# Gated cross-attention block with feed-forward on one core: the first four loads over two queues, and the gates' product after the first scores

### Which function is being tuned?

```python
q = layernorm(x)                                    # (8, 128, 512)
sim = softmax(ctx @ q^T * 128**-0.5, axis=1)       # ctx is key and value
x = x + tanh(g_xattn[0]) * einsum('ncd,nds->ncs', sim, ctx)
h = layernorm(x)
shared = relu(h @ up_w)**2 @ down_w                 # 512 -> 1024 -> 512
route = sum(top_2(h @ gate_w))                      # 8 experts
routed = ((h @ fc1_w) @ expert_w * route) @ fc2_w   # 512 -> 256 -> 256 -> 512
x = x + tanh(g_ffn[0]) * (layernorm(shared + routed) * gamma + beta)
```

### What does the change do?

The four first loads (x and ctx of batches 0 and 1) are each cut into rows 0 to 63, issued by SyncE, and rows 64 to 127, issued by ScalarE. SyncE's order is x, ctx, x, ctx as before. ScalarE issues its halves ahead of the two loads of the gates. Each of the four semaphores then gets 32 instead of 16 from group 0, and the waits count that. `spread_gates` moves behind the first `scores`, and ScalarE's tanh behind its copy of the second turned ctx.

```diff
+        def load_rows(engine, a, to, src, loaded):
+            rows = slice(a * P // 2, (a + 1) * P // 2)
+            engine.dma_start(to[rows], src[rows]).then_inc(loaded, 16)
...
-            load_x(0, 0)
-            load_ctx(0, 0)
-            load_x(0, 1)
-            load_ctx(0, 1)
+            for b in range(PAIR):
+                load_rows(sp, 0, xs[:, b, :], x[b], x_loaded[b])
+                load_rows(sp, 0, ctx[:, b, :], ctx_in[b], ctx_loaded[b])
...
-                pe.wait_ge(ctx_loaded[b], 16 * (n + 1))
+                pe.wait_ge(ctx_loaded[b], 16 * (n + 2))
...
-                pe.wait_ge(x_loaded[b], 16)
+                pe.wait_ge(x_loaded[b], 32)
...
             transpose_ctx(0, 0)
             transpose_q(0, 0)
-            spread_gates()
             transpose_ctx(0, 1)
             scores(0, 0)
+            spread_gates()
             transpose_q(0, 1)
...
-                act.wait_ge(ctx_loaded[b], 16 * (n + 1))
+                act.wait_ge(ctx_loaded[b], 16 * (n + 2))
...
+            for b in range(PAIR):
+                load_rows(act, 1, xs[:, b, :], x[b], x_loaded[b])
+                load_rows(act, 1, ctx[:, b, :], ctx_in[b], ctx_loaded[b])
             for g_at, g_in in enumerate((g_xattn, g_ffn)):
                 act.dma_start(gates_row[:, g_at:g_at + 1], ...).then_inc(gates_loaded, 16)
             ctxT_part(0, 0)
             qT_part(0, 0)
+            ctxT_part(0, 1)
             act.wait_ge(gates_spread, 1)
             act.activation(gates[:], lat_bank[:, 0:2], ACT.Tanh).then_inc(tanh_ready, 1)
-            ctxT_part(0, 1)
             exponentials(0, 0)
...
-                wait_apart(dve, x_loaded[b], 16 * (n + 1))
+                wait_apart(dve, x_loaded[b], 16 * (n + 2))
```

### What does the profiler show before the change?

The page is one execution under the profiler, slowest core; times in us unless marked ns, Lnnn a source line. Parts: engine busy times, 40 slices in busy tenths (PEclk is TensorE's granted clock), DMA queues, the critical chain, the costliest instruction groups (busy, mean ns, idle before and its releaser), DMA issues.

```text
span 161.4 us, 2873 instructions
## 1 busy us (share of the span) xinstructions
PE 150.4 (93%) x984; PEld 136.1 (84%) x984; DVE 88.8 (55%) x216; ACT 66.6 (41%) x125; POOL 56.7 (35%) x65
## 2 busy tenths in 40 slices
PE   7997899999999999999999999999999967999970
PEld 7863699998888999998888999988889957988960
DVE  1578686447777574265875863286776312031714
ACT  3367699955402078562020387631020571140000
POOL 1136999999559118000162163001441000000101
PEclk9999999999999999999999999999999998799997
DMA  5999996842000133200000110000001100000101
GB/s 164 300 363 356 361 325 220 130 128 71 2 0 0 69 130 130 65 4 0 2 2 33 48 49 0 0 0 0 0 0 69 65 0 0 0 4 0 39 26 65
DMA packets 9230, 13.00 MB, mean 81 GB/s; under 512 B 1156, under 2 KB 4740, under 8 KB 9220
## 3 DMA queue, kind: packets, MB, share of 16 engines
q1 hardware_dynamic: 8688, 12.34, 23.1%
q0 software_dynamic: 528, 0.52, 2.2%
q10 hardware_dynamic: 4, 0.00, 0.0%
HBM read 10.24 MB, written 2.10 MB: 76 GB/s over the span
## 4 chain that ended last, share of the span: by engine, by line
PE 87%; DVE 4%; DMA 3%; issue 1%; ACT 1%; POOL 1%; SPq 1%; DVEq 0%; POOLq 0%
PE down_bank L394 12%; PE down_bank L392 12%; PE down_bank L393 12%; PE up_bank L392 8%; PE up_bank L394 7%; PE up_bank L393 7%; PE lat_bank L392 5%; PE lat_bank L394 5%; PE lat_bank L393 5%; PE down_bank L431 5%; DMA ctx<-in_ctx_dram 3%; PE ctx_bank L399 3%; PE tok_bank L399 2%; PE latT_bank L542 1%; PE ctx_bank L394 1%
## 5 line engine op out<-in xcount | busy, mean ns | idle before, releaser
L392 PE MATMUL up_bank<-hT_hi,up_hi 128*128 128x256 f32 x96 | 28.5, 296 | 0.0
L394 PE MATMUL up_bank<-hT_hi,up_lo 128*128 128x256 f32 x96 | 27.8, 290 | 0.0
L393 PE MATMUL up_bank<-hT_lo,up_hi 128*128 128x256 f32 x96 | 27.8, 290 | 0.0
L392 PE MATMUL down_bank<-down_hi,act_hi 128*128 128x512 f32 (+1 forms) x72 | 27.8, 386 | 0.0
L394 PE MATMUL down_bank<-down_hi,act_lo 128*128 128x512 f32 (+1 forms) x72 | 26.6, 369 | 0.0
L393 PE MATMUL down_bank<-down_lo,act_hi 128*128 128x512 f32 (+1 forms) x72 | 26.4, 367 | 0.0
L1082 POOL TENSOR_TENSOR rstd_x<-rstd_x,neg_half 128x1 f32<-128x1 f32 x16 | 10.0, 660 | 42.2 <-DVE rstd_x L838 36.1
L1082 POOL TENSOR_TENSOR rstd_y<-rstd_y,neg_half 128x1 f32<-128x1 f32 x8 | 4.4, 548 | 47.0 <-DVE rstd_y L838 40.6
L392 PEld LDWEIGHTS up_bank<-hT_hi,up_hi 128*128 128x128 f32 x96 | 19.1, 199 | 0.6 <-DVE hT_lo L827 0.5
L393 PEld LDWEIGHTS up_bank<-hT_lo,up_hi 128*128 128x128 f32 x96 | 19.1, 199 | 0.1
L394 PEld LDWEIGHTS up_bank<-hT_hi,up_lo 128*128 128x128 f32 x96 | 19.1, 198 | 0.0
(11 more groups left out here) (132 smaller groups left out, 345.1 us busy)
## 6 DMA issues: line engine op xcount, KB each, us to landing
xs<-in_x_dram SPq DMA_DIRECT2D x8, 256.0 KB, 4.0
ctx<-in_ctx_dram SPq DMA_DIRECT2D x8, 256.0 KB, 2.8
raw<-in_L_ffn_up_w_dram SPq DMA_DIRECT2D x4, 512.0 KB, 8.3
raw<-in_L_ffn_down_w_dram SPq DMA_DIRECT2D x4, 512.0 KB, 4.8
out_dram<-xs SPq DMA_DIRECT2D x7, 256.0 KB, 2.0
raw<-in_L_ffn_fc_w_dram SPq DMA_DIRECT2D x2, 512.0 KB, 7.8
fc_lo<-raw POOLq DMA_DIRECT2D x1, 512.0 KB, 5.6
raw_expert<-in_L_ffn_expert_w_dram SPq DMA_DIRECT2D x1, 256.0 KB, 5.5
```

The lines of the kernel that those rows point to most:

```text
L392: pe.matmul(to, a_hi, b_hi, start=begins, stop=False)
L393: pe.matmul(to, a_hi, b_lo, start=False, stop=False)
L394: mm = pe.matmul(to, a_lo, b_hi, start=False, stop=ends)
```

### How long did it take before?

| | |
|---|---|
| median of 3 runs | 161.54 us |
| the profiled execution, its own time | 163.25 us |
| its span in the profile | 161.4 us |
| TensorE matmul busy | 150.4 us (93%) |
| VectorE, ScalarE, GpSimd busy | 88.8, 66.6, 56.7 us |
| DMA | 13.00 MB, mean 81 GB/s |
| chain that ended last | PE 87%, DVE 4%, DMA 3% |

### Faster or slower?

Slower: a run takes 2.6% more time than it did.

The changed kernel is slower: 166.28 us (median of 4 runs, 165.58 to 166.87) against 161.58 us (4 runs, 161.1 to 163.1); the ratio is 1.0261, 95% interval 1.021 to 1.0313. The predicted time was 160.9 us, between 160.1 and 161.9. Ratios are estimated from undisturbed runs alone while medians hold all runs, so a ratio need not be the quotient of two medians.

What follows compares the result with a forecast made beforehand. The prediction took TensorE to bound the kernel after about 20 us and the second ctx load to bound the start. Taking 0.6 of a possible 0.70 us gave 161.5 - 0.6 = 160.9 us, 8 in 10 between 160.1 and 161.9.

Steps and rivals of the forecast that it cites:

- What bounds the start, the landing of the second ctx: Start: the second ctx load, issued at 2.14, lands 4.90 us later; its transposes (7.08 to 7.74) and the first scores follow.
- the first scores gain at most 0.70 us, of which 0.6 are taken: Start: scores could move from 7.74 to 7.04, when the first turned q's copy is ready; 0.6 us was taken off 161.5.
- the split loads land earlier: First four loads: same bytes over the same 16 engines, second x and ctx 0.5 to 1 us earlier, first pair hardly earlier.
- the transposes and scores take what they took before: TensorE's start: second ctx's transposes, 7.08 to 7.74, would fit in the wait for the copy; no slower pace was counted.
- the gates' product leaves a wait and adds nothing: Ahead of the second copy: the gates' product (0.38 us at 6.33) and tanh leave the same wait, adding nothing to 0.70.
- GpSimd's subtraction of fc2 lets only 0.51 us pass: GpSimd: low part of fc2 ends 13.81, inverse root starts 14.32; 0.51 us passes freely, more only if the subtraction moves.
- The strongest way to the other side: Start: gates land after the first scores, TensorE stands at the spreading product, halves land no earlier; about 162.3 us.

### Why was the prediction wrong?

The main cause of the loss is that each of the four first loads was cut into two of 64 rows, which brought the data later and not earlier. Such a half takes about 0.60 us to issue where the whole load of 128 rows took 0.42, so the last part of the second ctx is issued 0.79 us later, and it lands at 8.42 and not 7.04 us. With the split alone, in the old order, the kernel took 165.44 us; the changed kernel took 166.28 and the kernel before 161.57 to 161.58. The ratio of the split alone is 1.0255, interval 1.0203 to 1.0307. With the halves issued all by SyncE it took 165.65 us, ratio 1.0233, interval 1.0139 to 1.0328, and an issue still 0.6 us, though that queue then had eight issues and not four. With whole loads shared by SyncE and ScalarE, in the new order, it took 163.07 us, ratio 1.0029, interval 0.9983 to 1.0075, and an issue 0.39 to 0.46 us. So it is the halving and not the second queue as such. One issue of a half took 0.87 us, and only with both queues issuing halves, so 0.27 of the 0.79 us may be the two together. Why a half takes longer to issue than a whole was not found out, nor why the last one lands 5.49 us after its issue and not 4.90: the same loads landed 4.82 to 5.69 us after it in other traces.

Point by point:

- What bounds the start, the landing of the second ctx: right for the trace it was read from and for the loss, not for every execution. The prediction said that the chain goes through this landing, its transposes, the first scores and the second q. With the split alone a landing 1.59 us later moved the first feed-forward product by 1.59 us, and from that product to the end the traces before and after both take 141.9 us. But in a second trace of the kernel before the transposes started at 6.68 us with no wait for the load, and the chain ran through TensorE's own work. There was less to win than the prediction thought.
- That the first scores gain at most 0.70 us, of which 0.6 are taken: sized too high. The chain of waits has the scores at 7.74 us and the timeline at 7.57, and the copy they wait for ends at 7.04. With whole loads over two queues the scores started at 7.17, just 0.05 us behind their copy, so 0.5 us is nearer. The 0.6 us was also read from an execution of 163.25 us and taken off a median of 161.5; in the second trace of the kernel before the scores start at 7.17 us without any change.
- That the split loads land earlier, "0.5 to 1 us" for the second pair, "hardly earlier" for the first: this step failed. The prediction counted the bytes, which are the same, and left the time to issue twice as many loads out of its sum. In the changed kernel's trace the second ctx landed 1.38 us later, and the first ctx was ready at 6.17 where it had been there by 4.65. It also took SyncE to issue the weights as early as before; the first of them was issued at 3.30 and not 2.61.
- That the transposes and scores take what they took before: not priced at all. In the changed kernel's trace TensorE had nothing to do for 1.32 us after its opening matmuls, and then ran at half pace until about 12.5 us: the scores 1.91 us against 1.06, four transposes 0.99 against 0.60. The trace's own record of the granted clock begins with the rise to full speed (2.4 GHz), at 12.46 us there and at 6.11 us in the kernel before. The runs show that the pace hangs on TensorE's work in the opening: with three more opening products, which fill the gap, the scores took 1.06 us and the kernel 164.60 instead of 166.28 us; in the kernel before with three fewer, and the loads as before, the scores took 1.73 us and the rise came at 8.94 us. The Trainium skill, page "TensorE: Matmul & The Clock Gate", section "What's actually happening", says that a slow clock is the default and that activity lifts it. The traces agree: one of these matmuls follows the other after 0.21 us ahead of the rise and after 0.11 us behind it.
- That the gates' product leaves a wait and adds nothing: half right. It does leave one, but the place it moves to is on the chain. With the new order alone the kernel took 163.18 us, ratio 1.0112, interval 1.0061 to 1.0163, and its trace shows the copy of the second q 0.50 us later (9.62 against 9.12). Executions at like granted clocks put the cost at about 0.4 us.
- That GpSimd's subtraction of fc2 lets only 0.51 us pass: never put to the test, since nothing came earlier.
- The strongest way to the other side (the gates land after the first scores, 162.3 us): the sign came about, this mechanism did not. The gates' product started at 11.22 right behind the scores, with no wait for a load. Even in the split with the old order, where TensorE stood 0.39 us for the gates, it cost nothing, as the second ctx came later still.

The sum of the two traces, before and after: the second ctx's transposes start 1.39 us later (8.47 against 7.08); from there to the end of the scores 2.82 us against 1.55, 1.27 more, at the slow pace; from there to the copy of the second q 1.47 against 0.49, 0.98 more, of which the order alone shows 0.44 (0.93 against 0.49) and the slow pace has the rest. That is 3.64 of 3.65 us. The medians differ by 4.7 us and not by 3.65, in the main because the first trace of the kernel before is of an execution 1.7 us above its median. A second trace of it starts the feed-forward at 19.19 us and takes 140.4 us from there, as the clock did not fall in its last part; against that one the changed kernel's trace has 3.99 us more in the start and 1.5 us more in the rest. How often each kernel pays the 1.5 us was not counted, but the mean granted clock of every execution is on record and says something of it. Of the 28 executions of the kernel before that were run beside the experiments, eight had 1.000 and took 161.13 to 161.84 us, and eight had 0.980 to 0.984 and took 162.17 to 163.62 us. The changed kernel's four had 0.974 to 0.990, never 1.000. The one of them in the range 0.980 to 0.984 took 166.87 us, 4.2 us above the median of four executions of the kernel before in that range (162.63). So the fall of the clock is a part of the medians' difference, and not the main part. This mean also counts a fall behind the last matmuls, which costs nothing, so the share is not exact. The landing of the first ctx and with it the gap varies too: the same halves gave 1.32 us in one execution and 0.39 us in another, so the slow pace is a part of the loss in some executions and not in all.

The Trainium skill, page "DMA: Bandwidth & Descriptors", section "Issuing engines are not separate DMA queues", says that starting transfers from several engines saves only the sequencer's time to issue them. The whole loads over two queues agree: the last of the four was issued at about 1.2 us and not at 2.14, the second ctx was transposed at 6.32 us and not at 7.08 or 6.68, and the time did not change by more than its uncertainty, though there the new order's cost is in it. Whether whole loads over two queues in the old order beat the kernel before was not tried.

### What carries over to other kernels?

Half a load is not half as dear to issue as the whole, here it was dearer: before a load on the critical start is cut, look at the issue durations of the sequencer's rows. Sharing whole loads over two queues cost nothing here, though no gain in time was shown for it either. A load that comes later costs more than its own delay where TensorE has only just begun: price the gap it opens by the matmuls' durations behind it. An instruction moved out of one wait should be laid against the chain at its new place, even one of 0.4 us. And a gain read from one trace should be looked for in a second trace of the same kernel before it is taken off the median.

### What was not expected of the hardware?

- In the start a load of 64 rows with 2 KB each (128 KB) took 0.57 to 0.62 us to issue, and one of the eight 0.87 with both queues at work (in all three traces with that split); a load of 128 rows (256 KB) 0.39 to 0.46 us, with one queue or two. The load right behind the halves is slow too: the expert weights took 0.59 us there and 0.43 us behind whole loads.
- In the start the matmuls' pace doubles (the same eight take 1.91 or 1.06 us) while the granted clock of the profile's stretches reads 1.00 throughout. The trace's record of the clock has no entry ahead of the first rise (12.46 us in the changed kernel, 6.11 in the kernel before), and the stretches count that time as full speed. There durations tell.
- Gaps of 0.39 and 0.61 us behind the opening matmuls left the quick pace in time for the scores, and gaps of 0.52 (behind a shorter opening) and 1.32 us did not, each in one execution. The gap's length alone does not decide.
- After the same 2.64 us of idle TensorE late in the span the granted clock fell to 0.50, which is 1.2 of 2.4 GHz, in one traced execution of the kernel before and stayed at 1.00 in the other; the part from the first feed-forward product on took 141.9 and 140.4 us.
